# Fewer score blocks of a batch computed in its own slots, more of them in the next batch's

### Which function is being tuned?

```python
h = acc = E                                   # E: 12500 x 128
for _ in range(2):
    h = l2norm(segment_sum(adj_val[:, None] * h[adj_col], adj_row)); acc = acc + h
g = acc / 3
seq = take_along_axis(g[items], alias)        # 512 sessions x 50 positions x 128
hs = masked mean of seq over the positions
nh = sigmoid(tanh([pos, seq] @ w1) @ glu1_w.T + glu1_b + hs @ glu2_w.T)
sess = sum((nh @ w2 * mask) * seq, axis=1)
scores = (12 * l2norm(sess)) @ l2norm(g).T    # 512 x 12500
```

### Which lines change?

One constant is changed. The functions below, which are as they were, deal out the blocks by it.

```diff
         SELECT_SLOT = 8
-        AHEAD = 14
+        AHEAD = 5
         HELD = 5
```

### Where does the old version spend its time?

The page is one execution under the profiler, slowest core; times in us unless marked ns, Lnnn a source line. Parts: engine busy times, 40 slices in busy tenths (PEclk is TensorE's granted clock), DMA queues, the critical chain, the costliest instruction groups (busy, mean ns, idle before and its releaser), DMA issues.

```text
span 2925.5 us, 99219 instructions
## 1 busy us (share of the span) xinstructions
PE 2577.6 (88%) x36445; PEld 2115.9 (72%) x36446; DVE 2006.0 (69%) x6098; ACT 1846.3 (63%) x4610; POOL 2088.2 (71%) x2040
## 2 busy tenths in 40 slices
PE   3799999999999999995899999999999999577888
PEld 2688887878878787783688878878888888434444
DVE  6687777778778788752377778777776766434454
ACT  1477777777777777772366667666766766434553
POOL 6777777777777777763777777777777777477630
PEclk8799999999999999996799999999999999758888
DMA  6412111111112111114122222222222222112323
GB/s 139 69 50 57 53 53 55 53 52 55 53 53 60 53 52 55 53 51 131 53 69 62 61 69 69 61 69 61 69 68 62 68 62 69 46 52 95 130 90 155
DMA packets 185723, 200.36 MB, mean 68 GB/s; under 512 B 103512, under 2 KB 142386, under 8 KB 185234
## 3 DMA queue, kind: packets, MB, share of 16 engines
q0 software_dynamic: 65024, 133.10, 16.1%
q1 hardware_dynamic: 120210, 60.75, 7.5%
HBM read 155.19 MB, written 38.51 MB: 66 GB/s over the span
## 4 chain that ended last, share of the span: by engine, by line
PE 42%; POOL 25%; issue 15%; ACT 8%; DVE 7%; DMA 1%; DVEq 1%; SPq 0%; POOLq 0%; ACTq 0%
POOL arena L632 25%; PE py L733 10%; PE win L712 7%; PE win L745 6%; PE py L745 4%; ACT stages L1042 3%; PE pt L772 3%; PE pm L722 2%; PE py L933 2%; PE pt L924 2%; DVE temps L1438 2%; ACT arena L1030 2%; DVE arena L1368 1%; DVE stages L1395 1%; PE win L942 1%
## 5 line engine op out<-in xcount | busy, mean ns | idle before, releaser
L632 POOL DMA_INDIRECT arena<-in_L_rec_E,idx_ring x916 | 1012.6, 1105 | 295.5 <-issue 269.1
L632 POOL DMA_INDIRECT arena<-h_scratch,idx_ring x916 | 881.9, 963 | 321.4 <-issue 320.2
L733 PE MATMUL py<-gnat,arena 128*32 128x128 f32 x21600 | 750.5, 277 | 92.8 <-ACT stages L1042 65.7
L733 PEld LDWEIGHTS py<-gnat,arena 128*32 128x32 f32 x21600 | 553.6, 110 | 181.4 <-issue 106.8
L1030 ACT ACTIVATE arena<-pm,stages 128x512 f16<-128x512 f32 (+1 forms) x756 | 485.8, 643 | 180.9 <-PE pm L722 173.0
L1391 DVE TENSOR_SCALAR stages<-arena,stages 128x128 f32<-128x128 f32 x1350 | 386.5, 364 | 247.9 <-PE win L745 123.3
L1368 DVE TENSOR_SCALAR arena<-arena 128x128 f32<-128x128 f32 x1840 | 495.6, 364 | 63.6 <-PE win L712 46.7
L745 PE MATMUL win<-stages 128*128 128x128 f32 x3600 | 536.4, 290 | 0.8 <-DVE stages L1391 0.8
L712 PE MATMUL win<-arena 128*128 128x128 f32 (+1 forms) x3088 | 440.1, 293 | 100.4 <-DMA arena<-h_scratch,idx_ring 53.0
L1049 ACT ACTIVATE arena<-arena,stages 128x512 f32<-128x512 f16 (+1 forms) x756 | 511.6, 677 | 23.6
L745 PEld LDWEIGHTS win<-stages 128*128 128x128 f32 x3600 | 440.3, 191 | 101.2 <-issue 76.8
(11 more groups left out here) (223 smaller groups left out, 2453.8 us busy)
## 6 DMA issues: line engine op xcount, KB each, us to landing
scores<-stages SPq DMA_DIRECT2D x24, 768.0 KB, 3.4
arena<-in_L_rec_E,idx_ring POOLq DMA_INDIRECT x916
arena<-h_scratch,idx_ring POOLq DMA_INDIRECT x916
h_scratch<-temps SPq DMA_DIRECT2D x24, 256.0 KB
small<-in_L_rec_E SPq DMA_DIRECT2D x24, 256.0 KB
g_scratch<-temps SPq DMA_DIRECT2D x24, 256.0 KB
scores<-arena SPq DMA_DIRECT2D x8, 768.0 KB, 3.3
arena<-g_scratch,cidx POOLq DMA_INDIRECT x100, 2.5
```

The source lines that it names most:

```text
L632: nc.gpsimd.indirect_dma_start(dst, None, src, bass.IndirectOffsetOnAxis(ap=index, axis=0)).then_inc(s, 16)
L733: last = mm(brow_ps[at, c * D:(c + 1) * D], oh[:, u % 2, c * P + j * TILE:c * P + (j + 1) * TILE], gnat_b[:, min(b % CH * LANES + j, BLK - ...
```

### How long did it take before?

| | before |
|---|---|
| time, median of 3 runs | 2926.26 us (2924.41 to 2939.82) |
| profiled execution: time, span | 2927.56 us, 2925.5 us |
| PE busy over the span | 2577.6 us (88%) |
| ACT busy over the span | 1846.3 us (63%) |
| DVE busy over the span | 2006.0 us (69%) |
| POOL busy over the span | 2088.2 us (71%) |
| mean granted TensorE clock | 0.941 of full speed |

### What happened to the run time?

New time over old: 0.9894, so faster.

| | before | after |
|---|---|---|
| time, median | 2926.15 us (4 runs, 2924.41 to 2939.82) | 2898.32 us (4 runs, 2896.55 to 2901.27) |
| ratio, 95% interval | | 0.9894 (0.9863 to 0.9925) |
| profiled execution: span | 2925.5 us | 2896.3 us |
| PE busy | 2577.6 us | 2550.2 us |
| mean granted TensorE clock | 0.941 | 0.951 |

The changed kernel is about 1% faster: 1.1% by the ratio of the runs, 27.8 us or 0.95% by the two medians. The instructions are the same in number, but TensorE is busy 27 us less. The lines of the page after on TensorE are these: first the engines' busy time, then the granted clock in 40 slices of the span.

The account below looks back on a forecast made before the run. The prediction took the chain through TensorE and ScalarE in turn as the bound in slots 9 to 12. Its terms, 17.6 + 8 - 18.6 = +7 us, gave 2933 us, slower by 0.2%, range 2918 to 2952 us.

Parts of the forecast that it names:

- What bounds the kernel there: Where the change acts, the chain runs through TensorE and ScalarE in turn, with no gather waited for.
- The saving in slots 9 to 12: Four slots, from 20.8 us down to 14.6 us with fewer blocks: 6.2 us saved a batch, 18.6 us over three.
- the price of the nine blocks in the stages of slots 0 to 7: Slots 0 to 7: nine more blocks at 0.65 us each cost 5.9 us a batch, 17.6 us over three.
- those that fall at half clock: Slots 0 to 7: four of nine blocks cost 0.65 us more each, 2.6 us a batch, 8 us over three.
- strongest way to the other side: Denser stages hold full clock where it was 0.50; each of three batches gains some 5 us besides, for 2912 us.
- All that is faster by over 0.5%: Whole kernel: the outcome of a time faster by over 0.5%, given a chance of 0.08.
- The fear that a thinner TensorE in slots 9 to 12 falls to half speed: Slots 9 to 12, then at clock 1.00, may drop to half speed: about 2 us a slot, up to 25 us.

### Why was the prediction wrong?

The prediction was 2933 us, slower by 0.2%, with a range of 2918 to 2952 us; the kernel took 2898.32 us, faster by about 1%.

The main cause of the outcome is a sum of two parts, read in the two traces. Slots 9 to 12, which lost 27 blocks over three batches, became 22.2 us shorter (75.2 to 52.9 us). Slots 0 to 8 of batches 1 to 3, which received the 27 blocks, became not longer but 7.9 us shorter (161.5 to 153.6 us), because TensorE's granted clock there rose from 0.76, 0.82 and 0.75 to 1.00, 0.97 and 0.92, two levels of 1.2 and 2.4 GHz averaged.

- What bounds the kernel there. The prediction said that the chain runs through TensorE and ScalarE in turn and that no gather is waited for. That held: after the change too, a slot between 9 and 12 is projection, tanh, one block's copy, column copy, and again.
- The saving in slots 9 to 12, forecast as 6.2 us a batch, was 7.4 us. The term was too small because a slot with one block takes 3.32 us and not 3.5 (three such slots make 0.5 us), and because the second block of slot 12 does not lie on the chain with its copy, as had been assumed (about 0.6 us).
- The step that failed is the price of the nine blocks in the stages of slots 0 to 7: 5.9 us a batch, and 2.6 us more for those that fall at half clock, 25.6 us over three batches. That four of the nine would fall there fits the kernel before, where about 71 of the 161.5 us were at half clock. But the half clock was taken as a fixed property of those slots, which any block put there has to pay. The runs showed that it gives way: with the blocks' matmuls in place about 10 us at half clock were left. Measured over slots 0 to 8, the 27 blocks came to -7.9 us.
- The prediction had this mechanism, as its strongest way to the other side, but gave it 2912 us and a small chance. All that is faster by over 0.5% had a chance of 0.08. It sized the gain at some 5 us a batch. By an estimate from the traces it was 7.5 to 8.5 us a batch: 27 blocks at 0.54 to 0.65 us would have added 14.6 to 17.6 us, and the slots became 7.9 us shorter.
- The fear that a thinner TensorE in slots 9 to 12 falls to half speed did not come true: 0.86 in the first batch (0.90 before), 1.00 in the other two. It did come true in part when the stages were kept thin as well: with the nine blocks moved to slot 8, two of the three stretches stood at 0.72 and 0.83.
- Even at full clock a block costs less than its 0.65 us of matmuls: a slot with two blocks takes 7.08 us and one with none 6.00 us, so 0.54 us each. The rest goes into short gaps that were there.

That the added matmuls raise the clock, and that this decides the time of the stages, was shown from both sides. With the matmuls of the 27 added blocks taken out again (one column left of each, all else as in the changed kernel), the time went up to 2921.83 us (2904.05 to 2939.38); in the slowest of its runs, the one that was profiled, the stages fell to clocks of 0.70, 0.70 and 0.56, and slots 0 to 8 took 189.9 us. With 81 matmuls whose results nobody reads added to the stages of the kernel before, the time went down, to 0.9951 of it (0.9927 to 0.9975), and slots 0 to 8 took 152.2 us in place of 161.5. Where the nine blocks went to slot 8 in place of the stages, the time was that of the kernel before (0.9998, 0.9973 to 1.0023), so emptying slots 9 to 12 alone was not enough: the nine blocks cost 6.45 us in slot 8, at full clock, and the stages kept their half clock (about 69 us of it).

A rule bears on this. The Trainium skill, TensorE: Matmul & The Clock Gate, Part 1: The HAM clock gate, has it that "the default state is throttled, and activity releases the throttle." The traces agree in direction: added matmuls raised the clock of the stages from about 0.78 to 0.94 and more. The same page's Terms put the penalty at the throttled time times (1 - K/N), half of it here; by that, 71 - 11 = 60 us less at half clock would give an estimate of 30 us. The runs are of that order and somewhat below: the added matmuls won 9.3 us net, after paying for 27 groups of 0.54 to 0.65 us each, so 24 to 27 us by this estimate.

Left open is what makes the clock fall, and why the kernel with the thinned blocks fell further than the kernel before. That a stage has few blocks does not by itself make it fall: in batch 0 of the kernel before, whose stages have no blocks at all, the clock was 1.00 from 2624 to 2656 us. In batch 1 of that kernel it was 0.50 from 2696 to 2712 us, in slots 0 and 1, then 1.00 from 2720 to 2736 us with a block in about every second stage, and 0.52 from 2736 to 2750 us, up to the end of slot 7. It fell there with no TensorE wait longer than 1.26 us since the start of slot 0, and the same wait stands in the changed kernel, where the clock of batch 1 stayed at 1.00.

### What carries over to other kernels?

Where a stretch shows the lower clock, do not price added matmuls at that clock: ask first whether they would end it. Here independent matmul work was worth most when it was dealt out, one piece to a stage, through a chain of small dependent steps that showed the lower clock in part; bunched where the clock was already full, it cost its time there and left the thin stages slow. Whether a stretch answers in this way has to be tried, for instance by adding matmuls that nobody reads. Cut the trace at the same instructions of every round and compare length and clock of each stretch, before and after.

### What did the runs show of the hardware?

A TensorE that the profile shows as busy throughout can be at either clock: in the last batch's stages, 12.00 of 12.00 us busy went with a clock of 0.50 where the blocks were thinned, and 12.00 of 12.00 us with 1.00 where matmuls were added. The busy share alone does not tell of the clock.

The scatter of runs goes with the clock too. The kernel before with added matmuls, at a mean clock of 0.950 to 0.954, ranged over 4 us in ten runs (2917.11 to 2921.09); the changed kernel with the added blocks' matmuls taken out ranged over 35 us, from 2904.05 us at a mean clock of 0.943 to 2939.38 us at 0.932, and 25 runs of the kernel before, at 0.933 to 0.947, over 26 us.
